# ScalarE's order in a graph convolution: the norm of an earlier tile before or after the next tile's own rows

## What was changed

In the second convolution ScalarE's `norm(j - 2)` is moved from behind `lay_own(j + 1)` to ahead of it. `next_slot` still comes before both, and `reload`, `features_out` and `turned_out` behind both. In the first convolution, which has no `norm`, the order stays.

```diff
@@ -1076,10 +1076,10 @@
                                             eng.wait_ge(rows_in[g], q * (16 * len(LANDS[g])) + 16 * len(LANDS[g]))
                                     next_slot(1, q + 1)
                                 conv_quads(eng, j, follow)
-                                if not isinstance(j, int) or j + 1 < NT:
-                                    lay_own(j + 1, 1 - par)
                             if not first and has(j, 2):
                                 norm(j - 2)
+                            if has(j, 0) and (not isinstance(j, int) or j + 1 < NT):
+                                lay_own(j + 1, 1 - par)
                             if not first and has(j, 0) and (not isinstance(j, int) or j + 1 < NT):
                                 reload(j + 1)
                             if not first:
```

## The program it belongs to

```python
edge_index = jnp.stack([src, dst])                 # 50000 edges, sorted by dst; 3125 nodes, 768 features, f32
h = jnp.maximum(_layernorm(x, axis=-1), 0.0)
x = x + gcn(relu(gcn(h, W1, b1)), W2, b2)          # gcn: D^-1/2 (A + I) D^-1/2 (x W^T) + b
h = jnp.maximum(_layernorm(x, axis=-1), 0.0)
x = x + gat(h, W_fc, attn_l, attn_r, W_res)        # 12 heads of 64; edge softmax, sum, residual, relu

def gcn_conv(x, edge_index, W, b, n_nodes):
    ...
    h = x @ W.T
    msg = h[src] * norm[:, None]
    out = jax.ops.segment_sum(msg, dst, num_segments=n_nodes)
    return out + b
```

## The kernel as it stood

| what | value |
|---|---|
| median of 3 runs (lowest to highest) | 1842.23 us (1838.16 to 1847.03) |
| the profiled execution's own time | 1840.74 us |
| its span | 1838.9 us |
| busy over the span: TensorE / VectorE / ScalarE / GpSimd | 75% / 44% / 51% / 65% |
| from 720 to 1190 us (second convolution): mean moved by DMA | 319 GB/s |
| there, one pass of `lay_own` (L1022), mean, 16 a tile | 325 ns |
| there, the three steps of `norm` (L1041, L1043, L1047), mean | 203, 295, 1026 ns |

### Profiler output for the unedited kernel

How to read it: one execution, slowest core, us unless ns; L and a number is a source line. 1 busy time by engine, 2 the same in 40 slices (tenths; PEclk the granted TensorE clock), 3 DMA queues, 4 the chain that set the end, 5 groups by cost and what they waited for, 6 DMA issues and landing times. The chain is left out here.

```text
span 1838.9 us, 52089 instructions
## 1 busy us (share of the span) xinstructions
PE 1381.2 (75%) x17518; PEld 955.6 (52%) x17519; DVE 805.8 (44%) x1275; ACT 939.0 (51%) x3075; POOL 1199.4 (65%) x1273
## 2 busy tenths in 40 slices
PE   5547888888888768888888888882667666666665
PEld 4324556565666445556666666551444444444444
DVE  7741121111112102222222222232888888888887
ACT  6622223322332233333433343332789988898895
POOL 5157667777777376666666666616777777777760
PEclk9988999999999989999999999995788888888888
DMA  8669999999999598998898898838999999999991
GB/s 267 234 216 323 340 328 330 330 334 337 332 330 340 177 328 304 326 322 318 312 331 322 313 328 320 315 133 289 316 357 351 350 349 349 346 349 354 349 337 59
DMA packets 136451, 567.57 MB, mean 309 GB/s; under 512 B 29943, under 2 KB 32079, under 8 KB 136393
## 3 DMA queue, kind: packets, MB, share of 16 engines
q0 software_dynamic: 96720, 479.66, 73.0%
q1 hardware_dynamic: 32563, 67.72, 10.6%
q10 hardware_dynamic: 7110, 19.43, 3.1%
HBM read 516.60 MB, written 50.12 MB: 308 GB/s over the span
## 5 line engine op out<-in xcount | busy, mean ns | idle before, releaser
L969 POOL DMA_INDIRECT ring_c<-table,slot_c x788 | 748.2, 950 | 350.1 <-issue 233.4
L1453 POOL DMA_INDIRECT ring<-table,slot_g x417 | 414.4, 994 | 130.6 <-issue 118.9
L1015 ACT ACTIVATE slot_c<-cidx 128x8 int32 (+1 forms) x104 | 21.3, 208 | 691.6 <-DMA ring_c<-table,slot_c 667.7
L1595 ACT ACTIVATE ring<-ring,weight x1152 | 279.1, 335 | 0.6
L1867 DVE TENSOR_TENSOR ring<-ring,ps_w 128x3120 f32 x72 | 242.7, 3399 | 4.2 <-ACT ps_w L1574 1.7
L1212 DVE TENSOR_TENSOR hots<-iota_w,cdl 128x192 f32<-128x192 bf16 (+1 forms) x204 | 71.6, 367 | 368.7 <-PE ps_sum1a L1174 120.2
L1157 PE MATMUL ps_yb<-weights,sum_tb 128*128 128x512 f32 (+1 forms) x576 | 206.4, 517 | 0.0
L1701 PE MATMUL ps_acc<-ring,hot_f 128*32 128x195 f32 x3136 | 160.3, 348 | 50.9 <-DVE ring L1867 46.7
L1157 PE MATMUL ps_ya<-weights,sum_ta 128*128 128x512 f32 (+1 forms) x576 | 193.8, 493 | 0.0
L1157 PEld LDWEIGHTS ps_yb<-weights,sum_tb 128*128 128x128 f32 x576 | 114.4, 203 | 86.1 <-issue 80.0
L1701 PEld LDWEIGHTS ps_acc<-ring,hot_f 128*32 128x32 f32 x3136 | 99.2, 115 | 112.3 <-DVE ring L1867 83.5
(11 more groups left out here) (380 smaller groups left out, 1754.9 us busy)
## 6 DMA issues: line engine op xcount, KB each, us to landing
ring_c<-table,slot_c POOLq DMA_INDIRECT x788
table<-weights SPq DMA_DIRECT2D x25, 396.0 KB, 7.5
table<-nodes SPq DMA_DIRECT2D x25, 384.0 KB, 3.9
table<-nodes ACTq DMA_DIRECT2D x25, 384.0 KB
turned_table<-weights SPq DMA_DIRECT2D x25, 384.0 KB
nodes<-in_x ACTq DMA_DIRECT2D x24, 384.0 KB
turned_g<-turned_table SPq DMA_DIRECT2D x24, 384.0 KB
out_x<-nodes SPq DMA_DIRECT2D x24, 384.0 KB
```

Of the source, the lines that this page charges most:

```text
L969: eng.indirect_dma_start(out=ring[:, k, :], out_offset=None, in_=table, in_offset=bass.IndirectOffsetOnAxis(ap=slot[t][:, at:at + 1], axis ...
L1015: eng.activation(slot[t][:, :], cidx[:, ds(q, 1), t * CS // 2:(t + 1) * CS // 2].rearrange("p a c -> p (a c)"), ACT.Copy).then_inc(slot_re ...
L1453: eng.indirect_dma_start(out=ring[:, b * RB + at * FROW:b * RB + (at + 1) * FROW], out_offset=None, in_=table3, in_offset=bass.IndirectOff ...
L1595: last = eng.activation(head, head, ACT.Copy, scale=weight[:, c, h:h + 1])
```

## Measured

Run time went up by 0.91%.

The changed kernel takes 1859.5 us (median of five runs, 1851.39 to 1862.73) against 1842.23 us (1836.03 to 1847.03), a ratio of 1.0091 with a 95% interval of 1.0056 to 1.0125. It is slower by 17 us, where 6.3 us were forecast. That lies inside the forecast range of 1840 to 1864 us, but not in the outcome that was called most likely, within 0.5% (0.60); slower by over 0.5% had been given 0.36.

The account below looks back on a forecast made before the run. The prediction took a closed loop to bound the kernel: rows landed, blocks, turn, product, next visit, freed buffers, next issues. An unabsorbed 0.5 us in 10 to 15 of 25 tiles gave 5 to 7.5 us: 1848.5 from 1842.2 us, range 1840 to 1864.

Parts of the forecast that it names:

- That nothing was shortened: Second convolution: moving the norm removes no instruction and cannot shorten the chain from last gathered rows landed to turn.
- That the reload would be exposed: ScalarE, second convolution: the reload's issue, formerly under the norm's last pass, stands ahead of the feature copy, about 0.5 us.
- The count: Second convolution: the exposed reload's 0.5 us counts in 10 to 15 of the 25 tiles, 5 to 7.5 us.
- The alternation: Second convolution: tiles alternate; in one kind TensorE waits 3.58 us for ScalarE, in the other the feature copy waits 1.73 us.
- GpSimd's wait for TensorE, once in a pair: Second convolution: GpSimd waits 7.4 us for TensorE once per pair of tiles, so a delayed issue in the other is absorbed.
- The stall of the norm for VectorE's reciprocal: ScalarE, one kind of tile: the norm, now first, stalls 3.2 us for the reciprocal; the turn comes about 1.9 us later.
- a following tile of the other kind: Next tile, where TensorE waits 3.58 us for ScalarE anyway and the reciprocal is ready: expected to absorb the 1.9 us delay.
- The alternative named for a clearly slower end: Second convolution: stalls not absorbed, 1.9 + 0.5 us in some 10 pairs, about 1866 us; slower by over 0.5% given 0.36.

## Afterwards

### Why the kernel became slower, and by more than forecast

**The main cause** is that the norm no longer hides the reload. The reload of a tile's input overwrites rows that ScalarE has just copied, so ScalarE waits for its own last block and then issues the DMA. In the kernel before the DMA was issued while the norm's last pass ran (issued 0.4 us into its 1.03 us) and nothing stood still. After, ScalarE idles 0.8 to 0.9 us there in every tile (15.8 us in 19 tiles), between the last block and the feature copy for which TensorE's turn waits. With the norm still first but the reload issued behind the feature copy, the kernel took 1.0019 times the time of before, instead of 1.0091: 0.72%, about 13 of the 17 us. With the order of before and only the reload put ahead of the norm, which opens the same gap (0.80 us), it took 1.0042 times as long, 7.7 us. And the stalls of the norm are not the main cause: with 7.8 us of stalls and no gap the ratio was 1.0019, with 7.3 us of stalls and the gap (the changed kernel with the bias of the second convolution left out) it was 1.0064.

**How the time of a tile adds up.** The ring of gathered rows is a loop through two tiles: a visit starts and frees buffers; GpSimd gathers 16 blocks into them; the rows land for the next tile; ScalarE then works up to the turn; TensorE turns, multiplies by the weights, and starts the visit after next. Twice the time of a tile is therefore the sum of three stretches. Means over the same 18 tiles of each trace, one execution each, in us:

| kernel | visit start to index copy of the next tile | index copy to turn | turn to visit | half the sum: one tile |
|---|---|---|---|---|
| before | 29.2 | 7.9 | 9.7 | 23.4 |
| after | 29.3 | 9.4 | 10.0 | 24.3 |
| norm first, reload behind the copy | 29.3 | 8.0 | 9.6 | 23.5 |
| order of before, reload ahead of the norm | 28.7 | 8.8 | 9.9 | 23.7 |
| order of before, reload behind the copy | 29.4 | 7.9 | 9.7 | 23.5 |
| after, without bias | 29.3 | 9.0 | 10.1 | 24.2 |
| before, without bias | 29.0 | 7.9 | 9.6 | 23.3 |

The first stretch, gathers and their landing, is the same before and after. Where only the reload was moved ahead of the norm it shrank by 0.5 us, and took up half of what the second stretch had gained there (0.9 us). The second grew by 1.5 us and the third by 0.3 us: 0.9 us a tile, 17 to 18 us in some 19 tiles, and 17 us were measured. Compare tiles of one kind, those whose blocks go to `ps_sum0b`, where neither the norm nor the feature copy is late: the second stretch was 7.71 us before, 7.81 us with the norm first and the reload behind the feature copy, and 8.80 us in the changed kernel. So 0.1 us is the new seam between norm and blocks, and 1.0 us is the reload's place (8.60 us when only the reload was moved ahead of the norm). The rest of the 1.5 us is stalls of the norm, 12.9 us in these 18 tiles, of which a part had been slack of TensorE. As the loop spans two tiles, half of each term counts: an estimate from these numbers is 0.5 us a tile for the exposed reload itself, 9 to 10 us in 19 tiles. The rest of the 13 us that its removal gave back came with it: shorter stalls (12.9 to 6.1 us in these tiles) and a shorter third stretch (10.0 to 9.6 us). This split is worked out from the table; no run shows its parts one by one.

**The third stretch** carries the clock. Here are the windows of TensorE's turn and of the product behind it, first after a wait of 2.58 us in the kernel after, then after next to no wait (0.13 us) in the kernel before (window, us, busy us and count, granted clock, DMA share, GB/s):

```profile
1049.20:1050.60 1.40, 1.36 (x7) 0.50 0.80 222
1050.60:1059.40 8.80, 8.80 (x27) 0.89 0.98 365
```

```profile
1057.40:1058.40 1.00, 0.96 (x7) 1.00 1.10 283
1058.40:1066.20 7.80, 7.80 (x26) 1.00 0.96 361
```

The six matmuls of the turn took 1.54 us at a grant of 0.50 (1.2 GHz) and 1.14 us at full clock (2.4 GHz); the 24 of the product took 8.89 us at a mean grant of 0.89 and 7.91 us at full clock. Before, 9 of the 18 products ran at full clock; after, 3 did. A wait does not always bring this: a turn of the changed kernel that followed 2.49 us of waiting ran at a grant of 1.00 (1097.40 to 1098.60 us), and its product took 7.91 us. From 720 to 1190 us the mean grant fell from 0.96 to 0.93. The mean loss is only the 0.3 us of the table.

Now the prediction, step by step:

- That nothing was shortened, since the turn waits for the feature copy and the copy still stands behind both norm and blocks, was right: with the reload ahead of the copy or behind it, no kernel with the norm moved was faster than the one with the norm in its old place by more than the runs can tell.
- That the reload would be exposed was right and is the main cause, but the term was too small. It was put at about 0.5 us, a little over the 0.35 us of the issue. In the tile shown of the changed kernel the gap measured 0.78 us: 0.31 us from the end of the last block to the issue, where the code has ScalarE wait for the semaphore of its own last block, 0.35 us of issue, and 0.11 us to the start of the copy. From the rows landed to the turn the reload's place made 1.0 us. The Trainium skill, in "DMA: Bandwidth & Descriptors", section "Anatomy of one DMA — SWDGE (gpsimd) path", says that DMA engines do not wait on semaphores: any such wait is made by the issuing sequencer before it dispatches the DMA. The trace agrees: the 0.31 us passes on ScalarE, ahead of the issue row.
- The count failed too. The 0.5 us was given to 10 to 15 tiles, those in which TensorE already waited. After the change it waits in all: the trace shows 19 waits for ScalarE's feature copy from 720 to 1190 us, where there were 15, and none of the 18 tiles of the table had under half a microsecond of it, where six had. The alternation on which the count stood was a state of the kernel before, and the move of the norm ended it. It ended too with the norm first and the reload behind the feature copy, where TensorE also waited in every tile, at 23.5 us a tile. So waits in every tile are hardly a cost by themselves; with the reload in the open as well, a tile took 24.3 us. Multiplied out, 0.9 us in all of some 19 tiles stand against the forecast 0.5 us in 10 to 15.
- That GpSimd's wait for TensorE, once in a pair, would absorb a delayed issue was not borne out. Its waits for TensorE grew from 67.3 us in 29 to 93.6 us in 37, and in the table the gathers and their landing took as long after each visit as before (29.3 and 29.2 us): a later visit made later gathers.
- The stall of the norm for VectorE's reciprocal came, but not as 3.2 us in every other tile: it was 15.9 us in 14 tiles, 1.1 us on average and 3.5 us at most. That it would cost little was right, though not by the route forecast, a following tile of the other kind, since the two kinds were gone. With the reload out of the way it cost nothing measurable; with the reciprocal made 1 us earlier, by leaving out the bias, the move of the norm still cost 0.85% instead of 0.91%. The alternative named for a clearly slower end, 1.9 us of unabsorbed stall in each pair and 1866 us, was nearer in time but not in cause.

What stays open: the gap alone cost 0.42% in the order of before and 0.72% in the changed one, and the two figures have intervals of about 0.2 and 0.4 points either way. The stalls are not the whole of this difference. With the bias left out, the last twelve regular tiles of the changed order have the gap and no stall at all, and still take 0.74 us a tile more than the same tiles in the order of before, against 0.86 us with the bias and its stalls; none of their twelve products ran at full clock, where six did in the order of before. How much of that is the gap and how much the clock was not separated. Why the order of before with the reload moved behind the feature copy was 0.26% slower was not pursued.

### What to carry to other kernels

When an operation is moved on an engine, look also at what it leaves uncovered. A DMA issued by a compute engine, with a wait for that engine's own last result, was free here under a long instruction that needs neither, and next to free behind the copy that TensorE waits for (ratios 1.0019 and 1.0026); put straight behind the result and ahead of that copy, it cost the wait as well as the issue. Size such a step by the gap that it will leave, not by the length of its issue row. And a pattern of fast and slow tiles in the trace before is not a fixed map of slack: when one link of the ring grows, count it in every tile.

### What the hardware showed that was not expected

A wait of ScalarE for its own just finished instruction, with the issue of one DMA behind it, left 0.8 to 0.9 us without work (7.0 us in 9 tiles of one kind, 8.8 us in 10 of the other), over twice the 0.35 us of the issue row. With the norm first and with it second, the same wait and issue behind the feature copy cost no more than 0.3%. Six matmuls of the turn took 1.54 us after a wait of 2.58 us, at a granted clock of 0.50, and 1.14 us after next to none, at 1.00; yet another wait of 2.49 us left the clock at 1.00. Leaving a full pass of VectorE (0.96 us a tile) out of the kernel before moved it by only 0.21%, 3.5 us.
